# Batch 1's in-projection among batch 0's steps, the w1/w3 remainders on GpSimd, and an order of its own for the second turn

**Profiler page.** The page is one execution under the profiler, slowest core; times in us unless marked ns, Lnnn a source line. Parts: engine busy times, 40 slices in busy tenths (PEclk is TensorE's granted clock), DMA queues, the critical chain, the costliest instruction groups (busy, mean ns, idle before and its releaser), DMA issues.

```text
span 656.6 us, 11054 instructions
## 1 busy us (share of the span) xinstructions
PE 552.8 (84%) x3658; PEld 410.0 (62%) x3658; DVE 435.0 (66%) x1368; ACT 251.0 (38%) x498; POOL 305.2 (46%) x364
## 2 busy tenths in 40 slices
PE   5547879899999998998998999788678799999673
PEld 3336657667767857856865865665334568887551
DVE  3767555937876877886886887635634675555395
ACT  2503404515524533543542552351252554553000
POOL 1061014004204833852762671664765367677383
PEclk9957998999999999999999999969759899999797
DMA  8999990000000110020020020020832666622892
GB/s 337 377 260 267 387 324 1 1 0 1 1 2 0 53 53 0 34 69 0 17 85 0 0 92 0 1 69 28 314 127 84 199 185 198 194 97 100 324 418 70
DMA packets 45143, 78.30 MB, mean 119 GB/s; under 512 B 3941, under 2 KB 35467, under 8 KB 44592
## 3 DMA queue, kind: packets, MB, share of 16 engines
q1 hardware_dynamic: 34848, 55.56, 26.0%
q0 software_dynamic: 7104, 16.98, 7.4%
q10 hardware_dynamic: 3152, 5.26, 2.2%
HBM read 37.09 MB, written 43.98 MB: 123 GB/s over the span
## 4 chain that ended last, share of the span: by engine, by line
PE 55%; DVE 17%; ACT 9%; issue 7%; POOL 7%; DMA 4%; DVEq 0%; POOLq 0%; ACTq 0%
PE ps L783 9%; PE ps L711 8%; ACT store_c L530 4%; PE ps L794 4%; PE ps L840 4%; PE ps L1010 3%; PE ps L852 3%; PE ps L984 3%; PE ps L968 3%; PE ps L734 2%; PE ps L756 2%; PE ps L810 2%; ACT uc L467 2%; POOL xtok L1620 2%; PE ps L925 2%
## 5 line engine op out<-in xcount | busy, mean ns | idle before, releaser
L1691 POOL DMA_INDIRECT xdisp<-send,slots x84 | 87.0, 1036 | 27.2 <-issue 27.2
L530 ACT ACTIVATE store_c<-ps 128x1024 f32<-128x1024 f32 x64 | 62.0, 1021 | 66.7 <-PE ps L840 66.7
L1702 POOL DMA_INDIRECT routed<-mix_gy,mix_where x64 | 62.9, 983 | 31.5 <-issue 24.5
L783 PE MATMUL ps<-x1hi,w13hi 128*128 128x256 f32 x256 | 61.0, 320 | 2.4 <-DVE hT L1249 2.2
L794 PE MATMUL ps<-w_sb,hT 128*128 128x256 f32 x256 | 60.5, 385 | 2.2 <-DVE hT L1249 2.2
L711 PE MATMUL ps<-xT,win 128*128 128x256 f32 (+1 forms) x192 | 53.4, 426 | 8.3 <-ACT uc L467 3.3
L1652 POOL TENSOR_TENSOR rs<-rs,mhalf 128x20 f32<-128x20 f32 x16 | 56.6, 3558 | 0.6
L794 PEld LDWEIGHTS ps<-w_sb,hT 128*128 128x128 f32 x256 | 46.9, 190 | 15.5 <-issue 7.2
L1627 POOL TENSOR_TENSOR rstdA<-mvA,ln_eps 128x2 f32<-128x2 f32 x8 | 1.6, 196 | 113.3 <-DVE mvA L1157 113.3
L783 PE MATMUL ps<-x1lo,w13hi 128*128 128x256 f32 x256 | 52.4, 287 | 0.0
L783 PE MATMUL ps<-x1hi,w13lo 128*128 128x256 f32 x256 | 52.2, 286 | 0.0
(11 more groups left out here) (253 smaller groups left out, 1223.9 us busy)
## 6 DMA issues: line engine op xcount, KB each, us to landing
routed<-send SPq DMA_DIRECT2D x1, 12288.0 KB, 82.5
xdisp<-send SPq DMA_DIRECT2D x1, 8832.0 KB, 50.5
mix_gx<-xdisp SPq DMA_DIRECT2D x16, 552.0 KB
mix_wex<-in_wexp SPq DMA_DIRECT2D x1, 6144.0 KB, 20.3
mix_wex<-routed SPq DMA_DIRECT2D x4, 1536.0 KB, 21.8
xtok<-in_x SPq DMA_DIRECT2D x1, 2048.0 KB, 17.7
w13raw<-in_w SPq DMA_DIRECT2D x2, 1024.0 KB, 20.6
out<-mix_lnE ACTq DMA_DIRECT2D x8, 256.0 KB, 3.0
```

Of the source, the lines that this page charges most:

```text
L530: nc.scalar.activation(prob[n % 2][:, 2 * p:2 * p + 2, :], ps[:, 3 + 2 * p:5 + 2 * p, :], ACT.Exp)\
L783: last = mm(halves(bank[1 + h % 2])[:, q, :], w[:, q, c, h * P:(h + 1) * P], v[:, c, :], start=c + n == 0, stop=c == DT - 1 and n == 2)
L1691: Gp.indirect_dma_start(out=xdisp, out_offset=bass.IndirectOffsetOnAxis(ap=to[:, t, k:k + 1], axis=0), in_=row[:, t, :], in_offset=None, b ...
L1702: Gp.indirect_dma_start(out=routed, out_offset=bass.IndirectOffsetOnAxis(ap=where[:, j, i:i + 1], axis=0), in_=gy[:, j % YBUF, i, :], in_o ...
```

**Old kernel.**

| | before |
|---|---|
| median of 3 runs | 658.49 us (658.41 to 662.59) |
| the profiled execution's own time | 658.86 us |
| its span in the profile | 656.6 us |
| TensorE busy | 552.8 us (84%) |
| VectorE busy | 435.0 us (66%) |
| GpSimd busy | 305.2 us (46%) |
| ScalarE busy | 251.0 us (38%) |
| mean granted TensorE clock | 0.939 |

**Task.**

```python
# layer A, for each batch x (256 tokens x 256)
u = x @ in_proj_w.T + in_proj_b              # 768 columns
uc = conv1d(u, short_w, taps=3) + short_b    # per channel
x0, x1, v = split(uc)
k = filter(...)                              # small sine MLP over positions, the same for all batches
y = (fftconv(v * x1, k) + bias * (v * x1)) * x0
x = layernorm(x + y @ out_proj_w.T + out_proj_b)
# layer B
hidden = silu(x @ W1.T) * (x @ W3.T)         # 1024 wide
x = layernorm(x + fwht(hidden) @ W2.T)       # fwht: Walsh-Hadamard transform
# layers C (attention) and R (router, experts) follow
```

**Modification.** The second batch's in-projection becomes three steps of TensorE (N.u0 to N.u2), ScalarE (N.e0 to N.e2) and VectorE (N.c0, N.c1) inside the first turn, in banks 3, 6 and 7; the first batch's three parts go to banks 0, 4 and 5, with the filter's small matmuls placed between them. The w1/w3 remainders are computed on GpSimd, after four row tiles of bias, and the other 12 tiles follow the first norm. The three butterfly steps of W2 stand at three places of the first turn instead of together after it. The second turn gets a list of its own. Semaphores are counted anew: layer A's count a_full is split into a_proj and a_full, and in the final part e_st is merged into e_acc.

```diff
-        FIRST = """F.0 A.u0 F.1 A.c0 A.u1 F.2 A.c1 A.u2 F.3 A.c2 A.vT A.real F.6 F.4 F.5 A.imag A.mix F.7 A.back A.out
-                   A.ln1 A.ln2 A.tr F.8""".split()
-        SECOND = [step for at_turn in ORDER for step in (at_turn,) + (("F.9",) if at_turn == "B.up3" else ())]
+        FIRST = """F.0 F.1 A.u0 A.u1 F.2 A.c0 A.c1 A.u2 F.3 F.8 A.vT F.12 A.c2 A.real F.4 F.5 A.imag F.6 N.u0 N.u1
+                   A.mix F.10 N.e0 N.c0 A.back N.e1 N.c1 A.out N.u2 A.ln1 A.ln2 F.7 A.tr N.e2 F.11""".split()
+        SECOND = """A.vT B.up0 A.real B.up1 A.imag A.c2 B.up2 F.9 B.up3 A.mix B.up4 B.up5 A.back B.up6 A.out B.up7
+                    B.down0 B.down1 A.ln1 A.ln2 B.down2 B.down3 B.ln1 A.tr B.ln2 B.tr""".split()
...
+        def a_bank(b, k):
+
+            return bank[((0, 4, 5, 0), (3, 6, 7, 4))[b][k] if isinstance(b, int) and b < 2 else 0]
...
             def a_u(b, part):
 
-                at(act, "a_full", b, part + 1, 9)
-                ago(act, "a_yx" if part == 2 else "a_vT", b, 1, 1)
+                at(act, "a_proj", b, part + 1, 3)
+                ago(act, "a_yx" if part == 2 else "a_Yi", b, 1, 1)
+                columns = halves(a_bank(b, part))
...
+            steps["F.12"] = lambda _: a_u(0, 2)
+            steps["A.u2"] = lambda b: None if at_first(b) else a_u(b, 2)
+            steps.update({f"N.e{k}": lambda b, k=k: a_u(b, k) for k in range(3)})
...
             def hadamard():
 
                 pe.wait_ge(i_w2, 6)
+                at(pe, "a_u", 1, 3, 3)
+                at(pe, "a_vtok", 1, 1, 1)
...
             def a_u(b, part):
-                a_wait(b, part)
-                if at_first(b) and part == 0:
-                    pe.wait_ge(s_u, 32)
+                if at_first(b):
+                    if part == 0:
+                        pe.wait_ge(s_u, 32)
+                elif at_second(b):
+                    if part == 0:
+                        pe.wait_ge(s_xT, 16)
+                else:
+                    a_wait(b, part)
                 for q in range(2):
                     m = 4 - 2 * part + q
                     for c in range(DT):
-                        last = mm(halves(bank[0])[:, q, :], win[:, c, m * P:(m + 1) * P], xT0[:, c, toks(b)],
+                        last = mm(halves(a_bank(b, part))[:, q, :], win[:, c, m * P:(m + 1) * P], xT0[:, c, toks(b)],
                                   start=c == 0, stop=c == DT - 1)
-                last.then_inc(S["a_full"], 1)
+                    if at_first(b) and q == 0:
+                        f_pe(part + 1)
+                last.then_inc(S["a_proj"], 1)
...
-            def w2_across():
+            def w2_across(n):
...
-            steps["F.8"] = lambda _: w2_across()
+            steps.update({step: lambda _, n=n: w2_across(n) for n, step in enumerate(("F.8", "F.10", "F.11"))})
...
-            steps["F.5"] = lambda _: with_bias(range(LT))
-            def with_bias_rest():
-
-                at(pool, "a_Yi", 0, 1, 1)
-                with_bias(range(LT, NB * LT))
-
-            steps["F.7"] = lambda _: with_bias_rest()
+            def w13_rest():
+                for q in range(2):
+                    pool.wait_ge(i_w13hi, q + 1)
+                    Gp.tensor_tensor(out=w13lo[:, q, :, :], in0=w13raw[:, q, :, :], in1=w13hi[:, q, :, :].bitcast(F32),
+                                     op=ALU.subtract).then_inc(i_w13, 1)
+
+            steps["F.5"] = lambda _: with_bias(range(2 * LT))
+            steps["F.6"] = lambda _: w13_rest()
+            steps["F.7"] = lambda _: with_bias(range(2 * LT, NB * LT))
```

More of the change, by code:

```diff
@@ L260, in mixed_kernel @@
         i_bout = sem("i_bout")
-        names = """a_full a_free a_u a_conv a_vT a_vtok a_Vr a_Yr a_Yi a_yx a_ln a_x1hi a_x1T a_dve a_pool a_var
+        names = """a_full a_proj a_free a_u a_conv a_vT a_vtok a_Vr a_Yr a_Yi a_yx a_ln a_x1hi a_x1T a_dve a_pool a_var
                    a_rstd a_kept a_Vi b_full b_free b_th b_g b_h b_ln b_x2T b_dve b_pool b_var b_rstd
@@ L267, in mixed_kernel @@
                    k_mm k_add c_gates q_wide q_up q_gt q_th q_g q_v q_h q_dn
-                   e_pe e_half e_p e_sum e_acc e_st e_var e_pow e_rstd e_ln""".split()
+                   e_pe e_half e_p e_sum e_acc e_var e_pow e_rstd e_ln""".split()
         S = {n: sem(n) for n in names}
@@ L337, in turn @@
                 for step in order:
-                    n = {"F": 0, "H": 0, "K": 0, "X": 0, "A": a, "B": b, "C": c, "R": r, "S": s, "T": r}[step[0]]
+                    n = {"F": 0, "N": 1, "H": 0, "K": 0, "X": 0, "A": a, "B": b, "C": c, "R": r, "S": s, "T": r}[step[0]]
                     if n is not None and step in steps:
@@ L375, in added_bank, with at_second @@
             return bank[(0, 2, 1, 2, 6, 4)[b]]
+        def at_second(b):
+            return isinstance(b, int) and b == 1
+        def a_bank(b, k):
+            return bank[((0, 4, 5, 0), (3, 6, 7, 4))[b][k] if isinstance(b, int) and b < 2 else 0]
         def at_first(b):
@@ L459, in a_u @@
             def a_u(b, part):
-                at(act, "a_full", b, part + 1, 9)
-                ago(act, "a_yx" if part == 2 else "a_vT", b, 1, 1)
+                at(act, "a_proj", b, part + 1, 3)
+                ago(act, "a_yx" if part == 2 else "a_Yi", b, 1, 1)
+                columns = halves(a_bank(b, part))
                 for q in range(2):
                     m = 4 - 2 * part + q
-                    nc.scalar.activation(u[:, m, 2:L + 2], halves(bank[0])[:, q, :], ACT.Identity,
+                    nc.scalar.activation(u[:, m, 2:L + 2], columns[:, q, :], ACT.Identity,
                                          bias=bin_sb[:, m:m + 1])
-                    last = nc.scalar.activation(uc[:, m, :], halves(bank[0])[:, q, :], ACT.Identity,
+                    last = nc.scalar.activation(uc[:, m, :], columns[:, q, :], ACT.Identity,
                                                 bias=bias2[:, m:m + 1], scale=sw[:, 2, m:m + 1])
@@ L471, in a_vtok @@
             def a_vtok(b):
-                at(act, "a_full", b, 4, 9)
-                nc.scalar.activation(vtok[:, :, :], halves(bank[0]), ACT.Copy).then_inc(S["a_vtok"], 1)
+                at(act, "a_full", b, 1, 6)
+                nc.scalar.activation(vtok[:, :, :], halves(a_bank(b, 3)), ACT.Copy).then_inc(S["a_vtok"], 1)
             def a_spec(b, k):
-                at(act, "a_full", b, 5 + k, 9)
+                at(act, "a_full", b, 2 + k, 6)
                 ago(act, "a_Yr", b, 1, 1)
@@ L482, in a_x1T @@
             def a_x1T(b):
-                at(act, "a_full", b, 9, 9)
+                at(act, "a_full", b, 6, 6)
                 ago(act, "b_full", b, 8, 10)
@@ L687, in f_pe @@
                         mm(view[:, 1, :], mat[first], taps[:, 1, :], start=True, stop=False)
-                        last = mm(view[:, 1, :], mat[wide], taps[:, 0, :], start=False, stop=True)
-                    last.then_inc(i_pe, 1)
+                        mm(view[:, 1, :], mat[wide], taps[:, 0, :], start=False, stop=True).then_inc(i_pe, 1)
             def hadamard():
                 pe.wait_ge(i_w2, 6)
+                at(pe, "a_u", 1, 3, 3)
+                at(pe, "a_vtok", 1, 1, 1)
                 for q in range(HT // 2):
@@ L721, in a_vT @@
             def a_vT(b):
-                a_wait(b, 3)
+                if at_first(b):
+                    at(pe, "a_u", 0, 1, 3)
+                elif at_second(b):
+                    at(pe, "a_u", 0, 2, 3)
+                else:
+                    a_wait(b, 3)
                 at(pe, "a_vT", b, 1, 1)
@@ L727, in a_vT @@
                     for m in range(DT):
-                        last = tr(halves(bank[0])[:, t, m * P:(m + 1) * P], vT[:, m, t * P:(t + 1) * P], ident)
+                        last = tr(halves(a_bank(b, 3))[:, t, m * P:(m + 1) * P], vT[:, m, t * P:(t + 1) * P], ident)
                 last.then_inc(S["a_full"], 1)
@@ L732, in a_dft @@
                 a_wait(b, 4 + k)
+                if at_second(b) and k == 0:
+                    at(pe, "a_x1T", 0, 1, 1)
                 at(pe, "a_vtok", b, 1, 1)
@@ L945, in _ @@
             steps = {**{f"K.{n}": lambda _, n=n: k_pe(n) for n in range(ROUNDS - 1)},
-                     **{f"F.{k}": lambda _, k=k: f_pe(k) for k in range(5)}, "A.u0": lambda b: a_u(b, 0),
+                     **{f"F.{k}": lambda _, k=k: f_pe(k) for k in (0, 4)},
+                     **{f"N.u{k}": lambda b, k=k: a_u(b, k) for k in range(3)}, "A.u0": lambda b: a_u(b, 0),
                      "A.u1": lambda b: a_u(b, 1), "A.u2": lambda b: a_u(b, 2), "A.vT": a_vT,
@@ L1123, in f_spectra @@
                 setup.link(V.tensor_copy(Kr[:, :, :], halves(bank[1])))
+                dve.wait_ge(i_pe, 6)
                 setup.link(V.tensor_copy(Ki[:, :, :], halves(bank[2])))
@@ L1128, in _ @@
                        "F.3": lambda _: f_taps(), "F.4": lambda _: f_spectra()}
[L1130 to L1133, removed]
-            def w2_across():
[L1137 to L1145, removed]
+            def w2_across(n):
```

(52 more changed lines are left out.)

**Predicted.** In the first two batch turns no engine was thought full; a chain through projection, filter, transform and layer norm sets the end. 658.5 - 9 (second turn) - 6 (first turn) = 643.5 us, range 638 to 650.

**Outcome.** New time over old: 0.9894, so faster.

The kernel after the change takes 652.19 us (median of 4 runs, 650.89 to 653.12) against 660.54 us for the kernel before in the same comparison (4 runs, 658.41 to 662.93): ratio 0.9894, 95% interval 0.9862 to 0.9925. It is faster by 1.1%, about half of the forecast 15 us.

The account below looks back on a forecast made before the run.

Parts of the forecast that it names:

- the forecast 15 us: Whole kernel: the predicted gain, 9 us from the second batch turn plus 6 us from the first, 658.5 to 643.5 us.
- Second turn, forecast -9 us: Second batch's in-projection, 54.1 to 65.5 us, leaves the chain: 11.4 us go, about 2.5 us of up-projections return.
- The 2.5 us charged for the up-projections: Second turn: two feed-forward up-projections hidden beside the in-projection must fit later, in TensorE's gaps, about 2.5 us.
- First turn, forecast -6 us: First batch's turn: bias adds leave GpSimd, two subtractions of 6.9 us each end near 44 us; norm may start 6 us sooner.
- The strongest way to the other side: First turn: GpSimd's subtractions take twice 13.8 us, delaying the norm 8 us; VectorE's 6.2 us come out bare; about 660 us.
- The gain hoped for from the bias adds: First turn: GpSimd's bias adds, ending at 49.96 us, give way to subtractions ending near 44; norm perhaps 6 us sooner.
- VectorE's added work, 6.2 us: First turn: two 1.2 us Walsh steps and eight 0.47 us convolution links, mostly while TensorE transforms and projects.
- TensorE's clock: First turn: out-projection took 3.8 us at half clock; with TensorE fed in the gap, the clock may fall less.

**Why the prediction was right in direction and wrong in size.**

**The main cause of the outcome.** The change takes 9.8 us out of the second turn and puts 5.6 us into the first. The first turn grew because GpSimd's two w1/w3 subtractions stop VectorE: a VectorE operation with both inputs in SBUF, met by a GpSimd operation that reads SBUF, ended only when GpSimd's was through. Two operations of the first spectrum (VectorE's products with the filter, on the path) took 4.9 and 4.6 us instead of 0.69 and 0.35 us, together 8.5 us more. With GpSimd only writing the same tiles, and for longer, they took 0.69 and 0.34 us and the kernel 643.18 us, 9.0 us less than the 652.19 us after the change. With the subtractions on VectorE instead, the kernel took 646.17 us. With nothing but the subtractions moved to GpSimd in the kernel before, it became slower by 0.32% (0.15 to 0.48%).

**Second turn, forecast -9 us: right in mechanism, its size in part by luck.** The forecast took out the 11.4 us in which the second batch's in-projection stood on the path, and charged 2.5 us for two up-projections that had run beside it. The turn took 46.3 us before and 36.5 us after. The in-projection of the second batch did find room: two of its three parts ran from 29.15 us on, while VectorE worked on the first spectrum, and the third behind the out-projection. The 2.5 us charged for the up-projections do not show in it. But the 12 late bias adds on GpSimd, which the forecast did not price, slow the second spectrum in the same way: five of its operations took 5.2 us in place of 2.7. With these adds held back the second turn took 33.7 us, 12.6 less than before, in the one execution profiled. So a gain larger than forecast and a loss that was not forecast came to about 9 us together. The kernel's time does not resolve the adds' price: 651.03 us with them held back, 652.19 without.

**First turn, forecast -6 us: wrong, it was +5.6 us.** The forecast had the block of bias adds leave GpSimd's path to the first norm and the two subtractions take its place. The step that failed is "two subtractions of 2,048 columns come ... 6.9 us each ... so the norm may start 6 us sooner". It priced the subtractions on GpSimd's own time alone and asked only when GpSimd would be free for the norm. Their own time was even shorter (4.77 us each, and they were through at 41.3 us, not 44). What was missing is their price on VectorE, 8.5 us. The strongest way to the other side, as the prediction saw it, had the two engines slow each other in one direction only: VectorE's traffic was to double GpSimd's time. That direction exists (in the kernel before, a bias add beside VectorE's 2.29 us subtraction took 2.71 us, where most take 0.72), but the loss came from the other, GpSimd holding VectorE.

**The gain hoped for from the bias adds was mis-sized too.** The chain of the kernel before shows an 11.57 us block of adds on GpSimd ahead of the first norm's rstd (the reciprocal of the standard deviation), and the forecast took 6 us of it. But the variance that rstd needs was ready only at 48.6 us, and the adds ended at 49.96 us, as GpSimd's and VectorE's timelines of the kernel before show:

```profile
49.93 0.19 POOL L1627 TENSOR_TENSOR rstdA<-mvA,ln_eps 128x2 f32<-128x2 f32 x1
```

```profile
48.44 0.15 DVE L1157 BATCH_NORM_AGGREGATE mvA<-statA 128x2 f32<-128x6 f32 x1
```

So the adds cost 1.3 us, not 11.6 and not 6. They owed that to the contention too: with the subtractions off VectorE in the kernel before, the same 14 adds took 9.59 us, and rstd no longer waited for them. The subtraction of 2.3 us on VectorE's chain was worth 1.2 us, the time by which the spectrum began sooner, since ScalarE's copy of its second input was ready no earlier (29.95 us after, 30.03 before). Without the stall, with GpSimd only writing, the first turn ended 3.0 us sooner than before (51.01 against 53.97): 1.3 us from the earlier spectrum, 1.2 us from the wait for GpSimd, 0.4 us from faster transposes of the norm's result. The time of that run, 643.18 us, lies next to the forecast 643.5 us by luck: by the profiles it is made of 3.0 us in the first turn, 9.8 in the second and 2.4 in the later turns, where the forecast had 6, 9 and nothing.

**VectorE's added work, 6.2 us, passes mostly beside TensorE: right behind the first spectrum, not quite ahead of it.** The forecast counted two Walsh butterfly operations of 1.2 us and eight convolution links; the trace has four such operations ahead of the out-projection. From the end of the first spectrum to the product that the out-projection reads, 3.9 us passed before and 3.9 us after: two Walsh operations and four convolution links ran while TensorE transformed back. Two more Walsh operations (2.3 us) stand ahead of the spectrum in VectorE's queue and can set when it begins. In the run with the late adds held back ScalarE's copy was done at 30.12 us, and VectorE came to the spectrum at 31.01 us, with the Walsh operations, four links and two copies ahead of it; two of the links took 1.70 us, against 0.88 elsewhere, beside GpSimd's first adds.

**TensorE's clock: partly wrong.** The forecast hoped that feeding TensorE would keep the clock up. Through the back transform and the out-projection the granted clock was 0.50 (the 1.2 GHz level) before and after, behind 9.7 and 13.0 us in which TensorE waited for the spectrum, and the out-projection still took 3.75 us. It rose only behind that: 0.81 over the last part of the in-projection and 1.00 over the four transposes, which took 0.68 us instead of 1.10. TensorE's order of work does not settle the level alone. With the subtractions late on VectorE, TensorE had the same work and a wait of 4.7 us, and its out-projection ran at 1.00; with GpSimd only writing the wait was 4.8 us, and it ran at 0.50.

**The rest, 1.7 us.** The kernel after is 4.3 us ahead at the end of the second turn and 6.0 us at the end. The later turns' order of work is that of before. Between the last A norm and the last router norm the profile of before has 107.1 us at a granted clock of 0.84, that of after 105.2 us at 0.87, and the kernel before with only the subtractions moved 104.4 us at 0.89. With GpSimd only writing it is 104.8 us at 0.87. The clock of that stretch goes roughly with the time; what sets it stays open.

**What to carry to other kernels.**

Before work goes from VectorE to GpSimd, list what VectorE runs at that time: in these runs operations with two SBUF inputs waited for GpSimd's reads. The move cost VectorE nothing beside operations with an input in PSUM (copies of 0.69 and 0.68 us beside a subtraction; products of an SBUF and a PSUM tile at their 0.42 us beside the adds), and it costs the kernel nothing where VectorE has slack. A busy block that stands on the chain of waits is worth no more than the distance to the second-latest input of what it releases; look that one up (here 1.3 us behind an 11.6 us block). Moving a later batch's independent matmuls into an early gap of TensorE, in banks of their own, gave most of what its stretch in the profile promised (9.8 of 11.4 us).

**What the runs showed of the hardware that was not expected.**

- GpSimd's reads hold VectorE to the end of GpSimd's instruction, and then again: after the first subtraction one VectorE operation got through, and the next waited for the second (4.89 and 4.71 us in the timeline, beside subtractions of 4.77 us each). The wait went with the size of GpSimd's instruction: beside adds of 256 columns VectorE's operations were longer by about 0.5 us each.
- Both sides pay. In the kernel before, the bias add that began 0.16 us behind VectorE's 2.29 us subtraction took 2.71 us, where most took 0.72. In the kernel after, the late adds took 0.96 us each (12 in 11.55 us) beside the second spectrum, and 0.69 us (12 in 8.29 us) where they were held until it was over.
- GpSimd's writes cost VectorE nothing here: eight memsets, 14.84 us in all, ran beside the spectrum and left it at 7.0 us. Copies that read PSUM took 0.69 and 0.68 us beside a subtraction, as ever.
- A subtraction of 128x2048 took 2.29 us on VectorE and 4.77 us on GpSimd. The Trainium skill (GPSIMD Engine Reference, section "4.1 Engine selection") calls GpSimd about 2 times slower for elementwise operations with two inputs; the ratio here is 2.1.
